# Seven low parts shared 4 to 3 between VectorE and GpSimd, in place of 3 to 4

## The edit

VectorE makes the low parts of tiles 1, 3, 5 and 6, and GpSimd those of 0, 2 and 4; before, GpSimd also made 6. On VectorE tile 6 follows tile 5 directly, at the same place of its list. What is computed, and the order in which TensorE takes it, stay. The semaphores' counts follow from the two lists.

```diff
-        VECTOR_LOWS = (1, 3, 5)
+        VECTOR_GROUPS = ((1,), (3,), (5, 6))
+        VECTOR_LOWS = sum(VECTOR_GROUPS, ())
         POOL_LOWS = tuple(t for t in range(TV) if t not in VECTOR_LOWS)
...
                 moved_low(s, POOL_LOWS[2])
-                moved_low(s, POOL_LOWS[3])
                 if last:
                     rotated(step_rope(s, 1))
                 qk_low(step_rope(s, 1))
...
                 moved_low(s, POOL_LOWS[2])
-                moved_low(s, POOL_LOWS[3])
                 if s + 1 == MOVED_STEPS[-1]:
                     masks_by_key(s + 2)
                 qk_low(step_rope(s, 1))
...
+            def lows(s, tiles):
+                for t in tiles:
+                    moved_low(s, t)
...
                 if more:
                     turn_blocks(s + 1, 2)
                     turn_blocks(s + 1, 3)
-                moved_low(s, VECTOR_LOWS[2])
+                lows(s, VECTOR_GROUPS[2])
...
                 add_y(s - 1)
-                moved_low(s, VECTOR_LOWS[2])
+                lows(s, VECTOR_GROUPS[2])
                 times_tables(step_rope(s + 1, 0))
                 v_low(step_value(s))
                 o_low(s)
```

More of the change, by code:

```diff
@@ L1703, in even_step @@
                     add_y(s - 1)
-                    moved_low(s, VECTOR_LOWS[0])
+                    lows(s, VECTOR_GROUPS[0])
                 else:
-                    moved_low(s, VECTOR_LOWS[0])
+                    lows(s, VECTOR_GROUPS[0])
                     times_tables(step_rope(s, 1))
@@ L1710, in even_step @@
                     turn_blocks(s + 1, 1)
-                moved_low(s, VECTOR_LOWS[1])
+                lows(s, VECTOR_GROUPS[1])
                 if more:
```

## The program it belongs to

```python
def _L0_attn_ref(hidden_states, Wq, Wk, Wv, Wo):      # x is (2, 1024, 512)
    H = 32; KV = 8; D = 128; WINDOW = 128
    ...
    q = q * cos + _rotate_half(q) * sin
    k = k * cos + _rotate_half(k) * sin
    ...
    scores = jnp.einsum('bhqd,bhkd->bhqk', q, k) / jnp.sqrt(jnp.asarray(D, q.dtype))
    band = jnp.abs(i - j) < WINDOW
    scores = jnp.where(band[None, None], -jnp.inf, scores)
    attn = jax.nn.softmax(scores, axis=-1)
    out = jnp.einsum('bhqk,bhkd->bhqd', attn, v)
    out = out.transpose(0, 2, 1, 3).reshape(B, S, H * D)
    return out @ Wo.T
...
x = _layernorm(x + _L0_attn_ref(x, L0_attn_Wq, L0_attn_Wk, L0_attn_Wv, L0_attn_Wo), axis=-1)
x = _layernorm(x + _L0_ffn_ref(x, ...), axis=-1)      # base layer and 8 low-rank experts, gated by a sparsemax
```

## Baseline

| | |
|---|---|
| time, median of 3 | 392.95 us |
| profiled execution | 393.02 us, span of its slowest core 391.1 us |
| PE busy | 376.6 us (96%) |
| DVE busy | 309.9 us (79%) |
| POOL busy | 282.5 us (72%) |
| ACT busy | 262.7 us (67%) |
| low parts on POOL, L518 | x48, 66.5 us, mean 1405 ns |
| low parts on DVE, L1532 | x36, 42.8 us, mean 1190 ns |
| chain that ended last | PE 44%, DVE 15%, SPq 13%, ACT 9%, POOL 8%, issue 6%, DMA 5% |

### Its profile

How to read it: one execution, slowest core, us unless ns; L and a number is a source line. 1 busy time by engine, 2 the same in 40 slices (tenths; PEclk the granted TensorE clock), 3 DMA queues, 4 the chain that set the end, 5 groups by cost and what they waited for, 6 DMA issues and landing times.

```text
span 391.1 us, 6126 instructions; the slowest of 8 cores (389.1 to 391.1 us)
## 1 busy us (share of the span) xinstructions
PE 376.6 (96%) x2111; PEld 323.8 (83%) x2111; DVE 309.9 (79%) x567; ACT 262.7 (67%) x424; POOL 282.5 (72%) x243
## 2 busy tenths in 40 slices
PE   7999998999999999999999999999899999999995
PEld 2898897897888898898988888889788877886895
DVE  1779887889797979797988979798788958675644
ACT  2534776584959778785959596776859487775321
POOL 2084777578797979976898979786887976778700
PEclk9999999999999999999999999999999999999999
DMA  7934233465647393837365573636475540430001
GB/s 156 326 96 151 80 111 107 96 173 129 168 112 182 101 221 93 202 88 181 117 174 149 150 199 94 153 100 159 123 179 167 162 108 0 134 111 0 2 0 55
DMA packets 19167, 49.96 MB, mean 128 GB/s; under 512 B 4416, under 2 KB 4928, under 8 KB 19136
## 3 DMA queue, kind: packets, MB, share of 16 engines
q1 hardware_dynamic: 19136, 49.57, 47.2%
HBM read 27.01 MB, written 0.52 MB: 70 GB/s over the span
## 4 chain that ended last, share of the span: by engine, by line
PE 44%; DVE 15%; SPq 13%; ACT 9%; POOL 8%; issue 6%; DMA 5%; ACTq 0%
SPq L419 12%; PE ps_s L670 5%; PE ps_s L672 5%; PE ps_s L671 5%; DVE p L1528 4%; DVE p_lo L1532 4%; DMA p<-p 3%; POOL p_lo L518 3%; ACT pM_hi L1180 3%; ACT p L1157 3%; PE ps_r L672 2%; PE ps_r L670 2%; PE ps_r L671 2%; DMA stage<-in_wv 2%; PE ps_t L792 2%
## 5 line engine op out<-in xcount | busy, mean ns | idle before, releaser
L1157 ACT ACTIVATE p<-p,neg_max 128x896 f32<-128x896 f32 x64 | 66.6, 1041 | 20.8 <-DVE neg_max L1513 20.8
L518 POOL TENSOR_TENSOR p_lo<-p,pM_hi 128x512 fp32r<-128x512 f32 x48 | 66.5, 1405 | 16.1 <-ACT pM_hi L1180 15.9
L494 POOL TENSOR_TENSOR rope_a<-rope_a,rope_s 128x512 f32<-128x512 f32 x28 | 39.5, 1410 | 32.4 <-DVE rope_s L1464 32.4
L1528 DVE STREAM_TRANSPOSE p<-p 128x896 f32<-128x896 f32 x48 | 51.9, 1094 | 3.6 <-ACT p L1163 3.2
L1510 DVE CUSTOM_DVE_ANT_0 p<-ps_s,mask 128x896 f32<-128x896 f32 x48 | 51.9, 1082 | 1.8 <-PE ps_s L672 1.6
L1163 ACT ACTIVATE p<-p,row_inv 128x896 f32<-128x896 f32 x52 | 52.6, 1036 | 0.4 <-DVE row_inv L1518 0.4
L1180 ACT CAST pM_hi<-p 128x512 fp32r<-128x512 f32 x84 | 47.3, 613 | 4.8 <-DMA p<-p 4.8
L670 PE MATMUL ps_s<-k_hi,q_hi 128*128 128x448 f32 (+2 forms) x128 | 47.9, 374 | 0.7 <-DVE rope_s L1464 0.6
L671 PE MATMUL ps_s<-k_lo,q_hi 128*128 128x448 f32 (+2 forms) x128 | 47.2, 369 | 0.0
L672 PE MATMUL ps_s<-k_hi,q_lo 128*128 128x448 f32 (+2 forms) x128 | 47.2, 369 | 0.0
L1532 DVE TENSOR_TENSOR p_lo<-p,pM_hi 128x512 fp32r<-128x512 f32 x36 | 42.8, 1190 | 3.1 <-ACT pM_hi L1180 3.1
(11 more groups left out here) (293 smaller groups left out, 1134.2 us busy)
## 6 DMA issues: line engine op xcount, KB each, us to landing
p<-p SPq DMA_DIRECT2D x192, 112.0 KB, 2.3
stage<-in_wq SPq DMA_DIRECT2D x18, 512.0 KB, 3.5
stage<-in_wo SPq DMA_DIRECT2D x16, 512.0 KB, 4.1
stage<-in_wk SPq DMA_DIRECT2D x8, 256.0 KB, 3.3
stage<-in_wv SPq DMA_DIRECT2D x4, 512.0 KB, 4.1
p<-in_xT SPq DMA_DIRECT2D x4, 256.0 KB, 7.5
p<-in_xT SPq DMA_DIRECT2D x2, 512.0 KB, 9.3
stage<-in_wv SPq DMA_DIRECT2D x2, 256.0 KB, 8.0
```

The lines of the kernel that those rows point to most:

```text
L494: nc.gpsimd.tensor_tensor(rope_a[:, r % 2, :], rope_a[:, r % 2, :], rope_s[:], ALU.add)\
L518: nc.gpsimd.tensor_tensor(raw_tile(s, t, p_lo), raw_tile(s, t), high_tile(t).bitcast(F32), ALU.subtract).then_inc(pM_split, 1)
L1157: nc.scalar.activation(row(s, h), row(s, h), ACT.Exp, bias=neg_max[:, s % 2, h:h + 1], scale=SCALE, accum_out=row_sum[:, s % 2, h:h + 1]). ...
L1528: nc.vector.transpose(row(s, h), row(s, h)).then_inc(blocks_turned, 1)
```

## Timing with the edit

Slower: a run takes 1.3% more time than it did.

With the change the kernel takes 398.5 us (median of 4 runs, 398.17 to 399.64) against 392.87 us before; the ratio is 1.013, with a 95% interval of 1.0107 to 1.0152. It is 5.6 us slower. The profiled execution has a span of 396.7 us on its slowest core (394.1 to 396.7 us over the eight).

The account below looks back on a forecast made before the run. TensorE is nearly full in the moved steps, each ending only once tile 6's low part is there; 3.6 us over twelve steps, plus about 1 in step 12, less about 1 for GpSimd: 3.5 us slower, 396.5 us, range 391.5 to 401.5.

Parts of the forecast that it names:

- That TensorE waits for GpSimd's last part: At a moved step's end, TensorE's weight loads waited 5.2 us, 8 times, for GpSimd's low parts, read as tile 6.
- the other side: At step's end VectorE gets tile 6 in directly, 0.5 us earlier in eight or so steps; kernel about 390 us.
- That the parts of VectorE and GpSimd meet, and VectorE's advantage shrinks: In the low parts the engines seem to take turns: VectorE's quickest takes 645 ns, its median 1184 ns.
- Which part has to let GpSimd pass: At step 3's end, tile 6 lets K's low part pass and is done at about 136.7, 0.6 us later.
- That VectorE's waits absorb most of its delay: VectorE's later work moves back 0.65 to 1.8 us per step; waits of 1.38 and 0.72 us absorb most.
- The 0.3 us per step: Net loss claimed for each of the twelve moved steps, 3.6 us together.
- What GpSimd's freed time is worth: GpSimd no longer makes tile 6's low part; about 1 us was taken off the loss for it.
- The 1 us in step 12: In step 12 VectorE makes its last parts together, adding about 1 us.

## Review

### Why the prediction was right, and where it was not

The prediction was for 396.5 us, slower by 3.5 us; the kernel takes 398.5 us, slower by 5.6 us (1.013, 1.0107 to 1.0152).

**The main cause.** The kernel is slower because VectorE, which took over the low parts of tile 6 from GpSimd, has a longer list in each step. It grew by 11.1 us (the low parts on it took 42.8 us before and 53.9 us after), and TensorE waited for what VectorE then made later. 8.2 us are the twelve moved parts themselves, at 0.68 us each. The remaining 3 us are longer waits for GpSimd in the parts that VectorE had before. The old wait did not go away with the part that had caused it: before, VectorE's tile 5 met GpSimd's tile 6; freed of that, GpSimd starts the low part of K or Q just ahead of tile 5, and VectorE stands until that is done (15.3 us in the twelve tile 5 parts before, 16.4 after). With GpSimd made to hold that one subtraction until VectorE had finished, tile 5 took 11.1 us, all 48 low parts 46.0 us, and the kernel 393.99 us against 393.38 us before (ratio 1.0018, 0.9995 to 1.004). The rest of the proof is that length alone does it: with the hold and 7.6 us of extra work added to VectorE, which met nobody, the kernel took 398.37 us against 392.96 us before. Side by side (VectorE's busy time is of the slowest core of the profiled execution; each ratio is to the kernel before on the same chip, 392.87, 393.38 or 392.96 us):

| kernel | VectorE busy, us | time, us | ratio to before |
|---|---|---|---|
| before | 309.9 | 392.87 | 1 |
| tile 6's low part made by nobody | 310.0 | 392.79 | 0.9975 |
| the change, GpSimd holds K's or Q's part until tile 6 is made | 313.5 | 393.99 | 1.0018 |
| the same, holds until tile 5 is made | 313.9 | 394.3 | 1.0028 |
| the change | 321.0 | 398.5 | 1.013 |
| the hold, and 7.6 us of extra work on VectorE | 321.1 | 398.37 | 1.0109 |
| before, with 18.4 us of extra work on VectorE | 330.4 | 408.6 | 1.0386 |

VectorE was busy 79% of the span before, which looks like room. It has 15% of the chain that ended last at 309.9 us and 18% at 313.5, but 33% with the change and 27% with the hold and the extra work, at 321 us both times.

**That TensorE waits for GpSimd's last part: misread.** The prediction began with 5.2 us that TensorE's weight loads waited for GpSimd's low parts, eight times, and put them down to the last of these parts, tile 6. But that figure is for all four of GpSimd's parts. Loads and matmuls together waited 7.1 us for them, of which 5.5 us were for tile 0, the first part, and only 1.6 us, in three steps, for tile 6. So the gain that the prediction allowed on the other side, tile 6 ready earlier in "the eight or so steps that wait for it", was hardly there to be had. With the change the waits for tile 6 grew to 4.1 us and came in eleven steps.

**That the parts of VectorE and GpSimd meet, and VectorE's advantage shrinks: right.** The prediction read it from a quickest part of 0.65 us beside a median of 1.18 us; moving twelve parts added 11.1 us, 0.93 us for each, in place of 0.65, though the moved parts themselves took 0.68. The Trainium skill, "SBUF — State Buffer", section "Who interferes with whom", has the two engines arbitrate for one pair of ports as an exclusive lock. The trace agrees: a part that takes VectorE 0.65 us at its quickest took about 1.7 us (2.27 less 0.6 for the second of the pair) when it came 0.15 us behind a subtraction of GpSimd.

**Which part has to let GpSimd pass: wrong.** The prediction left VectorE where it was in the step: tile 5 would meet GpSimd's tile 4, and tile 6 then K's low part. But VectorE itself came later, so that tile 5 met K's low part (0.15 us behind it), and tile 6 found GpSimd idle and followed directly: both took 2.27 us at the end of step 3, against 1.27 us, at the end of the same step, where GpSimd was held back until tile 5 was made. When it was tile 5's end that released GpSimd, VectorE still went straight on to tile 6, and GpSimd's part took 1.67 us in place of 1.29. That one subtraction of GpSimd per step would be let pass was foreseen, and the place was not. The prediction had also read that VectorE's tile 5 ended about 0.4 us after the first of GpSimd's two parts; that part took 1.29 us, so it was 0.55 us. The prediction's other side was that tile 6 gets in directly and the kernel gains 3 us. Tile 6 did get in directly, and the kernel lost; with tile 6's low part left out altogether only about 1 us came back.

**That VectorE's waits absorb most of its delay: the step that was mis-sized.** The prediction counted an idle time of 1.38 us for an exponential and one of 0.72 us for scores as slack. The second was, and it vanished. The first stayed at 1.38 us: the exponential waits for VectorE's own mask, so it came later by as much as VectorE did. A wait for an answer to one's own work is no slack. The first mask of step 4 came 2.67 us after the previous output was taken over, where it had been 1.53 us, and from it ran the path to TensorE: mask, ScalarE's exponential and high parts, GpSimd's first low part, TensorE's wait. That is why TensorE waited 8.8 us for tile 0, GpSimd's first part, where it had waited 5.5 us, though GpSimd had less to do. Step 4 is one of the larger cases: over ten steps the mask came 0.7 us later in the mean (2.65 us in place of 1.96). The 0.3 us per step measured 0.5 us (4.9 us over ten steps), and that with the gain from GpSimd's freed time already in it.

**What GpSimd's freed time is worth: about right.** About 1 us was taken off for it; leaving its fourth part out gained about 1 us (0.9975, 0.9953 to 0.9997), and that run also spared TensorE the waits for tile 6.

**The 1 us in step 12: the size is near, the reason is not.** It was put down to VectorE making its last parts together. From the output of step 11 to that of step 13 the cores took 0.6 us more in the mean. But they also took 0.4 us more where nobody made tile 6's low part and VectorE had only its old parts, so most of it is not VectorE's; where it comes from stays open.

VectorE's delay reaches TensorE in two ways: at a step's end, by tiles 5 and 6, and through the next step's masks, by tile 0. TensorE's waits for low parts in us, loads and matmuls together:

| kernel | tile 0 | tile 3 | tile 5 | tile 6 |
|---|---|---|---|---|
| before | 5.5 | 2.1 | 1.9 | 1.6 |
| the change | 8.8 | 2.4 | 5.9 | 4.1 |
| the change, GpSimd holds until tile 6 is made | 6.2 | 2.1 | 1.4 | 1.1 |
| the hold, and 7.6 us of extra work on VectorE | 9.3 | 2.1 | 1.6 | 2.2 |

With the change both ways are there. The waits do not add up to the time (they grew by some 10 us, the kernel by 5.6), so how the 5.6 us divide between the two is not shown. In the run with extra work tiles 5 and 6 were hardly waited for longer than before, and it was as slow: the second way alone can cost as much as the change.

### What to carry to other kernels

Before work is moved between VectorE and GpSimd, look at what the relieved engine does next: if it moves up another operation that contends, the receiver keeps the wait that it had and gets the moved work on top. If the relieved engine idles soon after, a wait that holds its next operation back can cost nothing; here it gave back nearly all of the loss, though it did not make the kernel faster than before. When a wait is to be the gain, ask which of the parts it was for: a sum over a line hides that. And count as slack only those waits of the receiver that end on somebody else's work: follow each wait one step back, and if it began on the receiver's own list, it shifts and absorbs nothing.

### What the runs showed of the hardware that was not expected

Who has to wait is settled by a tenth of a microsecond. At the end of step 3 K's low part started 0.15 us ahead of VectorE's tile 5 and cost it about 1 us. In nine steps, with K's or Q's part 0.15 to 0.57 us ahead, tile 5 ended 0.54 to 0.56 us after GpSimd's part: it stood for what was left of that part. Released by tile 5's end, GpSimd's part came about 0.15 us behind tile 6 and cost VectorE nothing, while its own duration went from 1.29 to 1.67 us. Where GpSimd had a run of parts ready, as in step 12 before the change, the two engines alternated, and two parts took VectorE 2.69 us.

In two runs with an extra subtraction on VectorE at a step's end, it took 1669 ns in the mean of eleven beside GpSimd, and 688 ns where GpSimd was held: a factor of 2.4 in the cost of one instruction, by what GpSimd did beside it.
